# Mixing heads with 64-row tiles and per-row scaled weights in a transformer block kernel

## The chip, the cores and the metric

The kernel runs on one core of one Trainium2 chip. The metric is device time in microseconds (us) of one execution of the whole program. Before the change the median of 3 runs was 904.35 us (901.05 to 905.14).

A core has TensorE (PE in the profile; PEld is its weight load), VectorE (DVE), ScalarE (ACT), GpSimd (POOL) and SyncE (SP, which here only issues DMAs). They run side by side and wait for one another through semaphores.

## The reference, cut to what matters

Eight samples go through a token mixer, an attention block with mixed heads, and a quantised feed-forward part. The change lies in the attention block. Per sample there are 257 rows (256 tokens and one class row), 16 heads of 64 columns:

```python
dots = jnp.einsum('bhid,bhjd->bhij', q, k) * scale
attn = jax.nn.softmax(dots, axis=-1)
attn = jnp.einsum('bhij,hg->bgij', attn, reattn_w)
mean = jnp.mean(attn, axis=1, keepdims=True)
var = jnp.var(attn, axis=1, keepdims=True)
attn = (attn - mean) * jax.lax.rsqrt(var + LN_EPS)
attn = attn * ln_gamma[None, :, None, None] + ln_beta[None, :, None, None]
out = jnp.einsum('bhij,bhjd->bhid', attn, v)
```

So for every pair (i, j) of rows the 16 probabilities of the heads are multiplied by a 16x16 matrix and normalised over the 16 results.

## The kernel before, in words

The order of the work is written out by hand, engine by engine: each engine has a function `iteration(b, ...)` that lists its steps for sample b, and `Stage` objects count semaphore steps. Iterations 1 to 5 are a loop, the others are written out; the iteration of sample b also holds the scores of sample b+1 and the token mixer of sample b+2. All in all there are 8 samples, so each stage below is passed 8 times. Everything named here is fp32.

**Scores** (`scores`, lines 501 to 566, 897 to 928, 1153 to 1216). Heads go in 8 pairs p, two pairs make a group g of 4 heads. For each pair TensorE projects q and k (L534), ScalarE copies them out (L900), TensorE forms the scores (L551, on two tiles of 64 rows, one per head), VectorE takes row maxima (L1192, L1195), and ScalarE writes exponentials and their row sums into `pst` (L917), which has two slots, one for even and one for odd groups. When a group is complete, VectorE adds the class column's exponential to the sums (L1170), takes reciprocals (L1172), forms the class probabilities (L1176) and multiplies the group's 8 blocks of 128x256 exponentials by the reciprocals (`normalise`, L1185): half of them at once, half one pair later.

**Regrouping** (`regroup`, lines 388 to 404). SP waits for each half group's normalised blocks and issues one DMA per head. It takes the 128 partitions (token rows i) of the head's block to 8 partitions of `pg`, 16 blocks of 2 KB to each: partition 32*(h//4) + h%4 + 4*k holds head h of the rows with i%8 = k. `xnt` and `pckt` are written in a permuted order of tokens so that 16 neighbouring partitions make one such row (L894, L1215). ScalarE's exponentials of groups 2 and 3 wait until the DMAs of groups 0 and 1 have left the slot (L913).

**Mixing** (`mix_heads`, lines 597 to 620). The mixing of a sample is 8 steps n = (it, jt, hf), each for 128 columns j and 64 rows i. A step is 8 matmuls with K = 128 (8 rows i by 16 heads), the stationary operand 128x128 from `pg`, and the moving operand `w_mix`, 128x128: block diagonal, a copy of the 16x16 matrix for each of the 8 rows. In fp32 each matmul stands in the trace as two instructions with a weight load each. Then ScalarE squares the result (L938), VectorE sums the squares over the heads (L1220), ScalarE and GpSimd make the inverse root (L946, L948, L1567, L1569; L1250 on VectorE finishes it), and VectorE multiplies PSUM by it into `an` (L1263). `an` has 16 heads one behind another, each of 258 columns, and L1263 goes through it heads innermost, so that neighbouring elements are written 1032 bytes apart. Three PSUM places are used in turn: step n+3 on TensorE waits for L1263 of step n. TensorE does the projections of v (`values`, L640) between the steps.

**After the mixing** of row tile 0 and the class parts (`class_parts`, L1226 to L1236, on VectorE ahead of step 5's end) TensorE turns the next sample's normalised tokens (`mixer_turn`, L497), ScalarE copies them to `xnt` (L894), TensorE multiplies `an` by v (`attend`, L670) with ScalarE copying out (L998, L1006), projects (L685), and starts the next sample's scores. Then come the feed-forward part of row tile 0, `attend` and `project` of row tile 1, the mixer of sample b+2, and the feed-forward part of row tile 1 (`ffn_x`, L1321, then `ffn_out`, `mixer_out` and `ffn_h` on VectorE). Steps 0 to 2 of the next mixing are put in by TensorE at the end (`begin_mixing`).

GpSimd's list (`iteration`, lines 1607 to 1627) is short: the inverse roots, copies, and element-wise parts of the token mixer.

## Time and profile before

| | |
|---|---|
| median of 3 runs | 904.35 us (901.05 to 905.14) |
| the profiled execution's own time | 896.37 us |
| span of its trace, first to last instruction | 894.6 us |
| mean granted TensorE clock in it | 0.933 of full speed |
| busy: PE, DVE, ACT, POOL | 735.4, 683.3, 438.7, 180.2 us |

The span is made of a set-up of some 100 us and eight passes of about 96.5 us that overlap. Times in the rows are us from the span's start; one pass in the middle, from 301.5 to 398.0, is used throughout. "Busy" of an engine is the time in which one of its instructions ran; "idle before" is the time that it stood still ahead of an instruction, with the instruction that ended it. Matmul ends are modelled, so neighbouring matmuls overlap in the rows.

### The profile page before, as it was taken

Reading aid. Unit: us, or ns where it says so; the run is one execution under the profiler, and the core shown is the slowest. Engines: PE = TensorE matmul, PEld = TensorE weight load, DVE = VectorE, ACT = ScalarE, POOL = GpSimd, SP = SyncE. Lnnn points to the kernel's source line nnn. Section 1 sums busy time; section 2 is a strip of 40 time slices with the busy share of each in tenths; the row PEclk is TensorE's granted clock in tenths of the full one; section 3 lists DMA queues with packets and bytes.
Section 4 is the critical chain, followed back from the end, with each engine's and each line's share of the span. In section 5 each row is a group of like instructions: output and inputs, shape, how many; then the busy total and the mean of one; then the engine's idle time right before and its main releaser. Section 6 shows DMA issues by size and latency. Waiting matters only on the chain.

```text
span 894.6 us, 14228 instructions
## 1 busy us (share of the span) xinstructions
PE 735.4 (82%) x4514; PEld 525.0 (59%) x4514; DVE 683.3 (76%) x1442; ACT 438.7 (49%) x1198; POOL 180.2 (20%) x367
## 2 busy tenths in 40 slices
PE   2758689988897989898898889898989889788654
PEld 2435466756574757566675667575766567456421
DVE  2587778788968896888878886889788896869444
ACT  1004536564647355744656355735475464646310
POOL 1207123013300242013301231023201330013000
PEclk9869799999998999999998999899999999989877
DMA  8400400140005000321014000410023000500000
GB/s 305 143 0 22 167 25 1 52 138 7 30 3 161 33 29 0 100 87 35 0 38 150 6 29 0 143 51 29 0 84 104 13 1 19 171 7 7 1 7 5
DMA packets 28102, 49.26 MB, mean 55 GB/s; under 512 B 2715, under 2 KB 9124, under 8 KB 27812
## 3 DMA queue, kind: packets, MB, share of 16 engines
q1 hardware_dynamic: 24340, 45.34, 15.2%
...
q8 instruction: 18, 0.29, 0.1%
...
## 4 chain that ended last, share of the span: by engine, by line
PE 33%; DVE 23%; issue 23%; ACT 8%; POOL 6%; DMA 6%; SPq 1%; POOLq 0%; ACTq 0%; DVEq 0%
PE big L534 5%; PE small L685 5%; PE big L551 5%; DMA pg<-pst 5%; PE small L534 5%; DVE an L1263 4%; PE big L617 4%; DVE pst L1185 3%; ACT pst L917 2%; DVE var L1220 2%; DVE mx L1192 2%; PE small L670 2%; ACT ot L1006 1%; PE big L715 1%; DMA tok_b<-in_tok_b 1%
## 5 line engine op out<-in xcount | busy, mean ns | idle before, releaser
L617 PEld LDWEIGHTS big<-w_mix,pg 128*128 128x128 f32 x1024 | 124.0, 197 | 48.2 <-DVE an L1263 37.4
L617 PE MATMUL big<-w_mix,pg 128*128 128x128 f32 x1024 | 130.9, 285 | 25.2 <-DVE an L1263 23.4
L917 ACT ACTIVATE pst<-big,nb 128x256 f32<-128x256 f32 x256 | 117.9, 474 | 47.2 <-DVE nb L1195 24.0
L1263 DVE TENSOR_TENSOR an<-big,rstd 128x1024 f32<-128x1024 f32 x64 | 131.6, 2057 | 2.8 <-DVE rstd L1250 0.2
L1192 DVE TENSOR_REDUCE mx<-big 128x4 f32<-128x1024 f32 x64 | 78.3, 1223 | 26.4 <-PE big L551 25.8
L938 ACT ACTIVATE sqb<-big 128x1024 f32<-128x1024 f32 x64 | 65.0, 1018 | 58.9 <-PE big L617 58.9
L551 PE MATMUL big<-qk_t 64*128 64x256 f32 x512 | 73.9, 408 | 20.3 <-ACT qk_t L900 20.3
L1220 DVE TENSOR_REDUCE var<-sqb 128x64 f32<-128x1024 f32 x64 | 76.5, 1203 | 0.8 <-ACT sqb L938 0.8
L1185 DVE TENSOR_SCALAR pst<-pst,rr 128x256 f32<-128x256 f32 x256 | 72.8, 349 | 0.0
L551 PEld LDWEIGHTS big<-qk_t 64*128 64x128 f32 x512 | 44.8, 188 | 45.6 <-ACT qk_t L900 27.1
L640 PE MATMUL small<-w_qkv,xnv 128*128 128x512 f32 x128 | 61.7, 605 | 4.0 <-DVE h L1363 4.0
L534 PE MATMUL small<-xnt,w_qkv 128*128 128x256 f32 x256 | 64.6, 396 | 0.0
L670 PE MATMUL small<-an,v 128*64 128x130 f32 (+1 forms) x768 | 55.1, 282 | 10.3 <-ACT ot L1006 8.6
L534 PE MATMUL big<-xnt,w_qkv 128*128 128x256 f32 x256 | 62.9, 389 | 0.7 <-DVE w_mean L1482 0.7
L685 PE MATMUL small<-w_out,ot 128*128 128x256 f32 x256 | 60.6, 391 | 3.1 <-ACT ot L1006 3.1
L685 PEld LDWEIGHTS small<-w_out,ot 128*128 128x128 f32 x256 | 49.0, 194 | 13.4 <-ACT ot L1006 3.9
L670 PEld LDWEIGHTS small<-an,v 128*64 128x64 f32 x768 | 43.7, 136 | 22.2 <-ACT ot L1006 15.0
L534 PEld LDWEIGHTS small<-xnt,w_qkv 128*128 128x128 f32 x256 | 46.6, 192 | 16.1 <-issue 8.3
L534 PEld LDWEIGHTS big<-xnt,w_qkv 128*128 128x128 f32 x256 | 46.7, 190 | 12.6 <-issue 7.2
L917 ACT ACTIVATION_READ_ACCUMULATOR pst<-big,nb 128x1 f32 x256 | 52.5, 205 | 0.0
L900 ACT ACTIVATE qk_t<-small 128x512 f32<-128x512 f32 x32 | 19.4, 605 | 63.2 <-PE small L534 63.2
L1032 ACT ACTIVATE hqt<-small 128x1024 bf16<-128x1024 bf16 (+1 forms) x17 | 16.4, 966 | 68.1 <-PE small L729 68.1
(200 smaller groups left out, 1224.7 us busy)
## 6 DMA issues: line engine op xcount, KB each, us to landing
pg<-pst SPq DMA_DIRECT2D x128, 256.0 KB
...
```

The source lines that it names most:

```text
L534: last = mm(bank[2 * (p % 2) + two][:, 0:T], w_qkv[:, c, two * INNER + p * P:two * INNER + (p + 1) * P], xnt[:, c, :], start=(c == 0), sto ...
L551: last = mm(big[p % 2][:, (j * TT + it) * T:(j * TT + it + 1) * T], qk_t[j * DH:(j + 1) * DH, p % 2, 0, it * P:(it + 1) * P], qk_t[j * DH: ...
L617: last = mm(mix_place(n)[:, i * P:(i + 1) * P], pg[:, hf * (IB // 2) + i, it * T + jt * P:it * T + (jt + 1) * P], w_mix[:], start=True, st ...
L640: last = mm(bank[3][:, :], xnv[:, c, tt * P:(tt + 1) * P], w_qkv[:, c, 2 * INNER + hf * 512:2 * INNER + (hf + 1) * 512], start=(c == 0), s ...
L670: last = mm(o_bank(it, g)[j * DH:(j + 1) * DH, q * T:q * T + n], v[:, jt, h * DH:(h + 1) * DH], an[:, jt, h, cols], start=(jt == 0), stop= ...
L685: mm(dst, ot[:, p, in_ot(it)], w_out[:, p, :], start=(p == 0), stop=False)
L917: last = A(pst[:, g % 2, h % GH, it, :], big[p % 2][:, (j * TT + it) * T:(j * TT + it + 1) * T], ACT.Exp, bias=nb[:, h, it:it + 1], scale= ...
L938: A(sqb[:, n % 2, :], mix_place(n)[:, :], ACT.Square, scale=0.5).then_inc(act_r.sem, 1)
L1185: last = V.tensor_scalar(pst[:, g % 2, j, it, :], pst[:, g % 2, j, it, :], rr[:, h, it:it + 1], None, ALU.mult)
L1192: V.reduce_max(mx[:, hs, :], big[p % 2][:, :].rearrange("p (h t l) -> p h t l", h=2, t=TT), AX)\
L1220: V.reduce_sum(var[:, n % 2, :], sqb[:, n % 2, :].rearrange("p (c g) -> p c g", g=H), AX)\
L1263: V.tensor_tensor(an[:, jt, :, c:c + 64].rearrange("p g c -> p c g"), mix_place(n)[:, :].rearrange("p (c g) -> p c g", g=H), rstd[:, n % 2 ...
```

## The change

- The exponentials are regrouped unscaled, with the total of each row as two more columns (514 instead of 512 per head and row); a head pair's DMAs wait for its totals (`total`) only. `normalise` is gone. VectorE forms the differences `dck`, ScalarE the class exponentials `eck`, and VectorE the totals per pair instead of per group.
- In `pg` head h of row k lies at partition 16*k + h. The order of the tokens is put in by a multiplication with a permutation matrix in `mixer_turn` and undone by another in `turn_class`; these two take the place of transposes by the unit matrix.
- VectorE takes the reciprocal of the regrouped totals (`row_scales`), between `ffn_stats` and `ffn_norm` of row tile 1. It waits for all 16 DMAs. GpSimd then multiplies `w_mix` by it, row by row, into `w_rows`, 4 instructions on 128x512 elements (`scale_weights`), between its step for `ffn_norm` and `mixer_out`. `w_rows` lies in slot 0 of `pst`.
- A mixing step has 30 matmuls instead of 8: with K = 64 (4 rows i by 16 heads), 64 moving columns, and 128 (the first two) or 64 stationary columns. The two halves of K go to two PSUM banks.
- `an` has two heads innermost: VectorE writes pairs of neighbouring elements, and `attend` reads every second element.

```diff
-        w_mix = sb("w_mix", [P, P])
+        w_mix = sb("w_mix", [P, QH * H])
-        pst = sb("pst", [P, 2, GH, TT, T])
+        pst = sb("pst", [P, 2, GH, PW])
+        w_rows = pst[:, 0, :, :].rearrange("p j m -> p (j m)")[:, 0:TT * IB * QH * H]\
+            .rearrange("p (t i x) -> p t i x", t=TT, i=IB)
-        pg = sb("pg", [P, IB, TT * T])
+        pg = sb("pg", [P, IB, PW])
-        an = sb("an", [P, TT, H, AW])
+        an = sb("an", [P, TT, HP, AW, 2])
@@ def rows_of(h):
-    base = h // GH * QG * GH + h % GH
-    return slice(base, base + (QG - 1) * GH + 1, GH)
+    return slice(h, P, H)
@@ regroup, SP
-                        if j % (GH // 2) == 0:
-                            sp.wait_ge(dve_s.sem, dve_s.at(b, (("p", j // (GH // 2)), g)))
                         h = g * GH + j
-                        sp.dma_start(pg[rows_of(h), :, :], pst[:, g % 2, j, :, :])\
+                        if j % 2 == 0:
+                            sp.wait_ge(dve_s.sem, dve_s.at(b, ("tot", h // 2)))
+                        sp.dma_start(pg[rows_of(h), :, 0:SUM + TT], pst[:, g % 2, j, 0:SUM + TT])\
                             .then_inc(s_sh[g % 2][j // 2], 16)
@@ mixer_turn, TensorE
-                        last = nc.tensor.transpose(bank[2][:, c * T + tt * P:c * T + (tt + 1) * P],
-                                                   xn[:, tt, c * P:(c + 1) * P], ident[:])
+                        last = mm(bank[2][:, c * T + tt * P:c * T + (tt + 1) * P],
+                                  xn[:, tt, c * P:(c + 1) * P], to_place[:], start=True, stop=True)
@@ mix_heads, TensorE
+                if jt == 0:
+                    pe.wait_ge(pool_w.sem, pool_w.at(b, (it, hf)))
                 for i in range(IB // 2):
-                    last = mm(mix_place(n)[:, i * P:(i + 1) * P],
-                              pg[:, hf * (IB // 2) + i, it * T + jt * P:it * T + (jt + 1) * P], w_mix[:],
-                              start=True, stop=True)
+                    ib = hf * (IB // 2) + i
+                    for half in ((0, P),) if i == 0 else ((0, 64), (64, P)):
+                        j = slice(it * T + jt * P + half[0], it * T + jt * P + half[1])
+                        for k_hi in range(2):
+                            rows = slice(k_hi * 64, k_hi * 64 + 64)
+                            last = mm(mix_place(n)[half[0]:half[1], k_hi * 512 + i * 64:k_hi * 512 + (i + 1) * 64],
+                                      pg[rows, ib, j], w_rows[rows, it, ib, :], start=True, stop=True)
@@ attend, TensorE
-                                      v[:, jt, h * DH:(h + 1) * DH], an[:, jt, h, cols],
+                                      v[:, jt, h * DH:(h + 1) * DH], an[:, jt, h // 2, cols, h % 2],
@@ mixer_turned, ScalarE
-                A(permuted(xnt[:].rearrange("p c l -> p (c l)")),
-                  bank[2][:, :].rearrange("p (t i k) -> p t i k", i=IB, k=QG), ACT.Copy).then_inc(act_a.sem, 1)
+                A(xnt[:], bank[2][:, :].rearrange("p (c l) -> p c l", c=MC), ACT.Copy).then_inc(act_a.sem, 1)
@@ scores, ScalarE
-                    if p % 2:
-                        act.wait_ge(dve_s.sem, dve_s.at(b, ("d", g)))
-                        hs = slice(g * GH, (g + 1) * GH)
-                        A(eck[:, hs, :], dck[:, hs, :], ACT.Exp).then_inc(act_s.sem, 1)
+                    act.wait_ge(dve_s.sem, dve_s.at(b, ("d", p)))
+                    hs = slice(2 * p, 2 * p + 2)
+                    A(eck[:, hs, :], dck[:, hs, :], ACT.Exp).then_inc(act_s.sem, 1)
@@ scores, VectorE
+                def total(p):
+                    hs = slice(2 * p, 2 * p + 2)
+                    dve.wait_ge(act_s.sem, act_s.at(b, ("eck", p)))
+                    V.tensor_tensor(pst[:, p // 2 % 2, 2 * (p % 2):2 * (p % 2) + 2, SUM:SUM + TT],
+                                    sums[:, hs, :], eck[:, hs, :], ALU.add).then_inc(dve_s.sem, 1)
-                def normalise(g, part):
-                    for j in range(part * GH // 2, (part + 1) * GH // 2):
-                        for it in range(TT):
-                            h = g * GH + j
-                            last = V.tensor_scalar(pst[:, g % 2, j, it, :], pst[:, g % 2, j, it, :],
-                                                   rr[:, h, it:it + 1], None, ALU.mult)
-                    last.then_inc(dve_s.sem, 1)
@@ VectorE
+            def row_scales(b):
+                for s in s_sh[0] + s_sh[1]:
+                    dve.wait_ge(s, 16 * 2 * (NGRP // 2) * (b + 1))
+                if not is_(b, 0):
+                    dve.wait_ge(pool_w.sem, pool_w.at(b - 1, (TT - 1, 1)))
+                V.reciprocal(rg[:], pg[:, :, SUM:SUM + TT].rearrange("p i t -> p t i")).then_inc(dve_w.sem, 1)
@@ mix, VectorE
-                    V.tensor_tensor(an[:, jt, :, c:c + 64].rearrange("p g c -> p c g"),
-                                    mix_place(n)[:, :].rearrange("p (c g) -> p c g", g=H),
-                                    rstd[:, n % 2, :].unsqueeze(2).to_broadcast([P, 64, H]), ALU.mult)\
+                    V.tensor_tensor(an[:, jt, :, c:c + 64, :].rearrange("p a c b -> p c a b"),
+                                    mix_place(n)[:, :].rearrange("p (c a b) -> p c a b", a=HP, b=2),
+                                    rstd[:, n % 2, :].unsqueeze(2).unsqueeze(3).to_broadcast([P, 64, HP, 2]), ALU.mult)\
@@ iteration, VectorE
-                ffn_x(b, ff, P, 1, (dve_o.sem, dve_o.at(b, ("h3", 1))), lambda: ffn_out(b, ff, P, 0))
+                ffn_stats(b, ff, P, 1, (dve_o.sem, dve_o.at(b, ("h3", 1))))
+                if do_scores:
+                    row_scales(b + 1)
+                ffn_norm(b, ff, P, 1)
+                ffn_quant(b, ff, P, 1)
+                ffn_out(b, ff, P, 0)
@@ GpSimd
+            def scale_weights(b):
+                pool.wait_ge(dve_w.sem, dve_w.at(b, "rg"))
+                for it in range(TT):
+                    for hf in range(2):
+                        ibs = slice(hf * (IB // 2), (hf + 1) * (IB // 2))
+                        G.tensor_tensor(w_rows[:, it, ibs, :], w_mix[:].unsqueeze(1).to_broadcast([P, IB // 2, QH * H]),
+                                        rg[:, it, ibs].unsqueeze(2).to_broadcast([P, IB // 2, QH * H]), ALU.mult)\
+                            .then_inc(pool_w.sem, 1)
@@ iteration, GpSimd
                 power(b, ff["pool"], ff["dve"], ve_f, rs_f, P, slice(1, 2), ("ve", 1))
+                if do_scores:
+                    scale_weights(b + 1)
```

## Rows read from the trace of the kernel before

**Rows 1.** Page, part 1: busy time of each engine over the span.
```profile
PE 735.4 (82%) x4514; PEld 525.0 (59%) x4514; DVE 683.3 (76%) x1442; ACT 438.7 (49%) x1198; POOL 180.2 (20%) x367
```
**Rows 2.** Stages of a pass: from:to, length, busy PE PEld DVE ACT POOL, clock, DMA, GB/s.
```profile
313.10:346.70 33.60, 27.90 (x204) 20.14 (x203) 31.72 (x45) 21.96 (x52) 13.40 (x35) 1.00 0.06 20
346.70:353.00 6.30, 6.30 (x33) 4.56 (x31) 1.06 (x4) 0.60 (x1) 0.23 (x2) 1.00 0.00 0
353.00:381.30 28.30, 24.23 (x128) 16.29 (x128) 22.60 (x68) 19.68 (x77) 0.56 (x1) 0.96 0.27 87
381.30:398.00 16.70, 16.44 (x119) 12.68 (x120) 14.97 (x29) 7.19 (x15) 2.83 (x4) 0.97 0.30 104
319.10:338.70 19.60, 16.93 (x103) 12.28 (x103) 18.39 (x29) 11.22 (x24) 7.33 (x22) 1.00 0.11 33
```
**Rows 3.** Groups of instructions: busy us, mean ns of one, idle before and releaser.
```profile
L1263 DVE TENSOR_TENSOR an<-big,rstd 128x1024 f32<-128x1024 f32 x64 | 131.6, 2057 | 2.8 <-DVE rstd L1250 0.2
L617 PE MATMUL big<-w_mix,pg 128*128 128x128 f32 x1024 | 130.9, 285 | 25.2 <-DVE an L1263 23.4 <-DVE qvar L1271 1.8
...
L1338 DVE TENSOR_TENSOR sqb<-big,sqb 128x1024 f32<-128x1024 f32 (+1 forms) x17 | 20.8, 1224 | 1.5
...
L900 ACT ACTIVATE qk_t<-small 128x512 f32<-128x512 f32 x32 | 19.4, 605 | 63.2 <-PE small L534 63.2
...
L1541 POOL TENSOR_TENSOR h<-h,tok_g 128x512 f32<-128x512 f32 x8 | 10.2, 1274 | 18.7 <-DVE h L1105 18.7
...
L894 ACT ACTIVATE xnt<-small 128x512 f32<-128x512 f32 x8 | 8.4, 1056 | 5.9 <-PE small L497 5.8
```
**Rows 4.** Timeline of PE, mixing to scores: start, us, instructions, idle before.
```profile
319.14 2.05 PE L617 MATMUL big<-w_mix,pg 128*128 128x128 f32 x16 [1.87 <-DVE an L1263]
...
338.69 0.66 PE L497 MATMUL small<-ident,xn 128*128 128x128 f32 x4 [0.43 <-DVE ack L1236]
...
343.95 1.16 PE L670 MATMUL small<-an,v 128*64 128x130 f32 x16 [0.51 <-ACT ot L1006]
...
353.00 1.14 PE L551 MATMUL big<-qk_t 64*128 64x256 f32 x8
```
**Rows 5.** Timeline of DVE in the scores: scaling of a half group and of the last.
```profile
363.87 1.13 DVE L1185 TENSOR_SCALAR pst<-pst,rr 128x256 f32<-128x256 f32 x4
...
381.84 2.19 DVE L1185 TENSOR_SCALAR pst<-pst,rr 128x256 f32<-128x256 f32 x8
```
**Rows 6.** Timeline of ACT: first exponential of pairs 4, 5, 6 and 7.
```profile
370.52 0.47 ACT L917 ACTIVATE pst<-big,nb 128x256 f32<-128x256 f32 x1 [1.63 <-DMA pg<-pst]
...
373.29 0.47 ACT L917 ACTIVATE pst<-big,nb 128x256 f32<-128x256 f32 x1 [0.35 <-DMA pg<-pst]
...
376.38 0.47 ACT L917 ACTIVATE pst<-big,nb 128x256 f32<-128x256 f32 x1 [0.57 <-DMA pg<-pst]
...
379.25 0.47 ACT L917 ACTIVATE pst<-big,nb 128x256 f32<-128x256 f32 x1
```
**Rows 7.** Timeline of all engines, feed-forward of row tile 1: POOL and DVE.
```profile
399.48 0.56 POOL L1523 TENSOR_TENSOR rs_f<-ve_f,neg_half 128x1 f32<-128x1 f32 x1
...
400.08 0.41 DVE L1105 TENSOR_SCALAR xn<-h,mv_f,rs_f 128x256 f32<-128x256 f32 x1 [0.81 <-POOL rs_f L1523]
...
402.57 0.48 DVE L1363 SCALAR_TENSOR_TENSOR h<-small,cd,h 128x256 f32<-128x256 f32 x1
...
405.01 0.70 POOL L1523 TENSOR_TENSOR rs_a<-ve_a,neg_half 128x2 f32<-128x2 f32 x1 [4.97 <-DVE ve_a L1098]
```
**Rows 8.** Timeline of all engines: a DVE instruction beside a POOL one.
```profile
341.82 0.20 DVE L1250 SCALAR_TENSOR_TENSOR rstd<-nww,y 128x64 f32<-128x64 f32 x1
...
343.48 1.04 POOL L1518 TENSOR_TENSOR xnv<-xnt,ones 128x512 f32<-128x512 f32 x1
...
343.95 0.65 DVE L1250 SCALAR_TENSOR_TENSOR rstd<-nww,y 128x64 f32<-128x64 f32 x1
```
**Rows 9.** Stages, part of the regrouping of the last groups (columns as in rows 2).
```profile
381.00:384.00 3.00, 2.85 (x13) 1.74 (x13) 2.62 (x12) 2.97 (x7) 0.00 (x0) 0.78 0.52 197
```

More of the change, by code:

```diff
@@ L47 @@
 AW = T + 2
+SUM = TT * T
+PW = SUM + QG
 CQ, ONE = P, P + 1
@@ L82, in rows_of, with place_of @@
 def rows_of(h):
-    base = h // GH * QG * GH + h % GH
-    return slice(base, base + (QG - 1) * GH + 1, GH)
-def head_of(row):
-    return row // (QG * GH) * GH + row % GH
+    return slice(h, P, H)
+def place_of(token):
+    half, k_hi, i, k_lo = token // 64, token // 32 % 2, token // QH % (IB // 2), token % QH
+    return k_hi * 64 + k_lo * IB + half * (IB // 2) + i
 class Stage:
@@ L305, in build @@
         act_s = stage("act_s", [("q", 0)] + [x for p in pairs for x in
-                      ([("q", p + 1)] if p < HP - 1 else []) + [("e", p)] + ([("eck", p // 2)] if p % 2 else [])
-                      ] + ["eq"])
-        finish = ["tot", "r", "pck", ("p", 0)]
+                      ([("q", p + 1)] if p < HP - 1 else []) + [("e", p), ("eck", p)]] + ["eq"])
+        finish = ["r", "pck"]
         dve_s = stage("dve_s", ["sck", "sq", "mq", "nq"]
                       + [x for p in pairs for x in
-                         [("mx", p), ("nb", p)]
-                         + ([("d", p // 2)] if p % 2 else [])
-                         + ([(f, p // 2 - 1) for f in finish] if p and p % 2 == 0 else [])
-                         + ([(("p", 1), p // 2 - 1)] if p > 2 and p % 2 else [])]
-                      + [(f, NGRP - 1) for f in finish + [("p", 1)]] + ["rq", "pq", "pckt"])
+                         [("mx", p), ("nb", p), ("d", p)] + ([("tot", p - 1)] if p else [])
+                         + ([(f, p // 2 - 1) for f in finish] if p and p % 2 == 0 else [])]
+                      + [("tot", HP - 1)] + [(f, NGRP - 1) for f in finish] + ["rq", "pq", "pckt"])
         pool_s = stage("pool_s", ["pcc"])
+        dve_w = stage("dve_w", ["rg"])
+        pool_w = stage("pool_w", [(it, hf) for it in range(TT) for hf in range(2)])
         r_order, sq_order, a_order = [], [("sq", 0), ("ln", 0), ("ex", 0), "qs", "cs", ("sq", 1)], [("v", 0)]
@@ L572, in turn_class @@
                 for it in range(TT):
-                    last = nc.tensor.transpose(bank[2][0:H, it * P:(it + 1) * P], pck[:, it, :], ident[:])
+                    last = mm(bank[2][0:H, it * P:(it + 1) * P], pck[:, it, :], to_token[:], start=True, stop=True)
                 last.then_inc(pe_s.sem, 1)
@@ L916, in scores @@
                             h = 2 * p + j
-                            last = A(pst[:, g % 2, h % GH, it, :],
+                            last = A(pst[:, g % 2, h % GH, it * T:(it + 1) * T],
                                      big[p % 2][:, (j * TT + it) * T:(j * TT + it + 1) * T], ACT.Exp,
@@ L1196, in scores @@
                                            op0=ALU.mult, op1=ALU.min).then_inc(dve_s.sem, 1)
-                    if p % 2:
-                        g = slice(p // 2 * GH, (p // 2 + 1) * GH)
-                        dve.wait_ge(dve_s.sem, dve_s.at(b, ("nb", p)))
-                        V.tensor_tensor(dck[:, g, :], nb[:, g, :], nsck[:, g, :], ALU.subtract)\
-                            .then_inc(dve_s.sem, 1)
-                        if p > 2:
-                            normalise(p // 2 - 1, 1)
-                    elif p:
+                    dve.wait_ge(dve_s.sem, dve_s.at(b, ("nb", p)))
+                    V.tensor_tensor(dck[:, hs, :], nb[:, hs, :], nsck[:, hs, :], ALU.subtract)\
+                        .then_inc(dve_s.sem, 1)
+                    if p:
+                        total(p - 1)
+                    if p and p % 2 == 0:
                         finish_group(p // 2 - 1)
@@ L1207, in scores @@
                         between[p]()
+                total(HP - 1)
                 finish_group(NGRP - 1)
-                normalise(NGRP - 1, 1)
                 dve.wait_ge(act_s.sem, act_s.at(b, "eq"))
@@ L1490, in _ @@
             mixer_y(1)
+            row_scales(0)
             mixer_out(1)
@@ L1649, in _ @@
             mixer_values(1)
+            scale_weights(0)
             mixer_out(1)
@@ L1695 @@
         "w_qkv": chunks(x["L0_attn_w_qkv"]).reshape(P, MC, 3 * INNER),
-        "mix_rep": x["L0_attn_reattn_w"][[head_of(r) for r in range(P)]], "mix16": x["L0_attn_reattn_w"],
+        "mix_rep": x["L0_attn_reattn_w"][[r % H for r in range(P)]], "mix16": x["L0_attn_reattn_w"],
         "gamma": np.repeat(x["L0_attn_ln_gamma"], DH).reshape(HP, P).T,
```

38 lines of the change are left out of this document (20 added, 18 removed).

## The prediction

> **What bounds the kernel now.** I read the page's busy shares first: PE is busy 82% of the span, DVE 76% [rows 1]. These are averages, so the stage table of one pass came next [rows 2]. From 313.1 to 346.7 (mixing, class parts, first products with v) DVE is busy 31.72 of 33.6 us: DVE sets the end there and PE, at 27.90, waits for it. From 346.7 to 353.0 PE is never idle. From 353.0 to 381.3 (scores) PE is busy 24.23 of 28.3, so short waits still decide. From 381.3 to 398.0 PE is busy 16.44 of 16.70. The groups say what binds the mixing [rows 3]: 64 evictions L1263 of 2057 ns are the largest group, and the mixing matmuls' 25.2 us of idle time is ended by L1263 in 23.4. Each pass has 8 of either, so time is won per pass by a shorter eviction while DVE binds, and by shorter matmuls only as far as PE binds next.
>
> **Mixed values with two heads innermost.** L1263 writes 1024 elements, neighbours 1032 bytes apart, in 2.06 us. L1338 handles 1024 elements per partition, one operand in PSUM, and writes without gaps in 1.22 [rows 3]. The new eviction writes in pairs; its bounds are 1.22 (as without gaps) and 2.06 (as now). I take 1.22, since the new order writes neighbours in twos and reads PSUM in order. That is 0.83 (2.057 less 1.224) off each. Five of the eight (steps 0 to 4) lie ahead of the class parts, after which PE goes on without DVE at 338.69 [rows 4]; the other three stand beside the turn, the products with v and the projection, where PE binds. So at most 5 x 0.83 = 4.2 us per pass come off. What is late next is PE: from 319.1 to 338.7, with five mixing steps in it, PE has only 19.6 - 16.93 = 2.67 idle [rows 2], so the gain is at most 2.67 plus what the five steps themselves lose.
>
> **Mixing on four tiles.** A step now is 16 matmul instructions and takes 2.05 [rows 4]. Taking 0.29 for the last one's tail [rows 3], one instruction of 128 columns costs (2.05 - 0.29)/15 = 0.117. The new step has 30 matmuls, 60 instructions of 64 columns. One after another they take 60 x 0.0585 = 3.5, against 16 x 0.117 = 1.87 now. The trace shows tiles in use: the attend matmuls on two column tiles take (1.16 - 0.29)/15 = 0.058 per 130 columns, the scores on two row tiles (1.14 - 0.29)/7 = 0.121 per 256 [rows 4]; both are half the price by columns, so two tiles run at once. Two at once give 1.76 here, four 0.88: these and 3.5 are the bounds. I take 1.3, between two and four, since row pairs and column pairs each halve, and nothing shows four together. The ceiling is then 2.67 + 5 x (1.87 - 1.3) = 5.5, over 4.2, so DVE's 4.2 stands; with two at once it is 2.67 + 0.55 = 3.2. The matmul with the order matrix is 8 instructions in place of 4, +0.47; the copy after it no longer permutes, 1.056 to the 0.605 of L900's plain copy of the same size, -0.45 [rows 3]: nothing. Moving the class values into pairs and the plain `pckt` copy are nothing, small and beside PE. The mixing stage: **-4.0** (4.2 less 0.2 for joints; bounds -2.7 and -4.2).
>
> **Scores without the scaling.** L1185 goes: 8 instructions, 2.2 us per group, some 9 per pass [rows 5]. DVE binds here only through the regrouping. Pair 0's two DMAs now leave after its totals, about 360.6, instead of after the scaling that ends at 363.87 + 1.13 = 365.0: over 4 us earlier. The exponentials of pairs 4, 5 and 6 wait 1.63, 0.35 and 0.57 for these DMAs [rows 6], 2.55 together. Next late is PE with the next pair's scores, at a pitch of some 3 us (370.52, 373.29, 376.38, 379.25). The bounds are 0 and -2.55; I take **-1.2**, about half, as the exponentials that start earlier soon meet that pitch. The single `dck`, `eck` and total per pair instead of per group add 4 x 3 short instructions; DVE, with 22.60 of 28.3 less 9, covers them, and ScalarE, 19.68 of 28.3, its four [rows 2]; bare they would cost 12 x 0.2 (L1250 alone, [rows 8]) = 2.4 at most, a third of it on the chain. On SP the 16 DMAs and their order stay; each pair is issued earlier, and behind a waiting pair stand only the later ones. At 381.84 DVE no longer scales the last group [rows 5], but from there PE is nearly full, so this gives nothing.
>
> **Row totals and weights per row.** `row_scales` is one reciprocal of 16 values per row on DVE, about 0.2 by L1250 alone [rows 8]: **+0.2**. Behind its wait for the 16 DMAs stand the norm, feed-forward part and mixer of DVE, on which all engines wait. The last DMAs now land before 385, so with four microseconds' earlier leave there is no wait near 399.5, where POOL's root comes [rows 7]. `scale_weights` is four POOL instructions of 512 elements: 1.04 (L1518, [rows 8]) to 1.27 (L1541, [rows 3]) each, 4.2 to 5.1 together, into the 4.97 us in which POOL now stands idle until 405.01 [rows 7]. PE's first step waits for the first quarter alone. But DVE works alongside: L1105, L1363 and others [rows 7]. What this costs is in one pair of rows: L1250 takes 0.20 alone and 0.65 beside L1518, ending (344.60) as POOL's ends (344.52) [rows 8]; each of four instructions can so hold DVE up to 1.0. Bounds 0 and +4.0; I take **+2.0**, as some of DVE's work there is PSUM reads and not all meets POOL.
>
> [...]
>
> **Sum.** -4.0 - 1.2 + 0.2 + 2.0 = -3.0 per pass; 8 x -3.0 = -24. The profiled execution's own time is 896.37, so 872; it lies 8.0 below the median of 904.35, and against the median that is **880**. All unknowns at their good ends: (-4.2 - 2.55 + 0.2 + 0) x 8 = -52, 852; at their bad ends, two tiles at once: (-2.7 + 0 + 0.2 + 4.0 + 0.8 for the bare instructions) x 8 = +18, 923. All on one side is unlikely; the likeliest case's own range is 858 to 900.
>
> **Rivals.**
> *A, slower: the regrouping becomes the bound.* In `pg` a head's 8 destination partitions are now 16 apart instead of 4. Should neighbouring transfer engines then meet at one place, a pair's DMAs would run at half speed. Today the flow is 197 GB/s [rows 9]; two heads are 2 x 128 x 2048 bytes = 0.52 MB, 2.66 us, so 5.3 at half speed, more than PE's pitch of 3. From the end of scaling to the released exponential of pair 4 pass 370.52 - 365.0 = 5.5 today [rows 5, 6], 2.9 of it ahead of the flow; so the flow begins near 360.6 + 2.9 = 363.5 and pair 3 lands at 363.5 + 4 x 5.3 = 384.7. Pair 7's exponentials, which need its slot, move there from 379.25: +5.4 in place of -1.2. The last pair lands at 405.9, where `row_scales`, now near 399.5, would stand at 404.9: +1.0. That is 6.6 + 1.0 on top of -3.0, +4.6 per pass, or +3.6 if PE's waits cover 1.0: 933 to 941, say 938. It decides from 4.4 us per pair (0.6 of today's rate). Against it: today's sources have 16 neighbouring partitions per engine and flow at this rate, but reading, and in turns.
> By the Trainium skill ("SBUF — State Buffer", "Door 1: The DMA port swizzle") bits 2 to 4 and 6 of the partition number choose the port, so partitions 16k + h reach only four ports, where 4k reached eight. By that rule rival A holds, and the time would be 938; no row here has such destinations, and it gives A the second chance.
> *B, slower: the four tiles take turns.* 3.5 per step instead of 1.87 makes PE late by 5 x 1.63 - 2.67 = 5.5 instead of 4.0 early: +6.5 per pass, 956. It decides from about 2.4 per step. Against: both pairings halve in rows 4.
> *C: the change doesn't do what it says.* If writes in pairs cost what single ones do, the mixing gains nothing: 0 - 1.2 + 0.2 + 2.0 = +1.0, 912.
> The Trainium skill ("Vector Engine (DVE) Microarchitecture Reference", "5.2 Measured stream behaviour on trn2") says that pairs of adjacent words on an 8-byte boundary stream at full rate; no row here shows it, and by it C would fall.
>
> **How the numbers follow.** The forecast has 0.58, A 0.22, B 0.07, C 0.05. The remaining 0.08 is a clock that falls: it is 1.00 in the mixing and 0.78 from 381 to 384 [rows 2, 9], a mean of the two levels 2.4 and 1.2 GHz; I have no price for it. The range 857 to 940 holds the forecast, C and most of A, and leaves out B. A measurement of this kernel can tell about 0.5%, 4.5 us, from no change. The forecast case gives faster 0.55 and same 0.03 (its end near 900); the rest adds 0.03 to faster and 0.05 to same; slower is A, B and nearly all of C: 0.34.
>
> **What would show each step.** In the changed profile L1263 near 1220 ns, and the wait before the mixing matmuls ended by another instruction than it; a step's matmuls span about 1.3; class parts come some 4 us earlier relative to step 3's start. L1185 gone and L917 no longer waiting for DMA; regrouping near 200 GB/s, near 100 if A. Four POOL instructions of 1.0 to 1.3 each, with DVE instructions beside them longer than [rows 7]. Wrong if steps span over 2.4, if L1263 stays near 2, or if exponentials or `row_scales` wait for DMAs.

## Result and the profile after

The changed kernel takes 963.75 us (median of 4 runs, 956.55 to 972.57) against 902.7 for the kernel before (median of 4 runs, 898.25 to 905.14). The run at 972.57 fell in a slower state of the chip, and the ratio of the other runs is 1.066 (95% interval 1.055 to 1.076). The forecast was 880, the range 857 to 940. The profiled execution took 958.95 us, its span 957.2, at a mean granted clock of 0.879 (before: 0.933).

Part 1 of the page after, which answers to [rows 1]: DVE is busy 79 us less, PE about as long as before, POOL 32 us more; the span has grown by 63. The busy shares have fallen: the time went into waits.

```profile
PE 740.5 (77%) x7378; PEld 505.3 (53%) x7378; DVE 604.6 (63%) x1258; ACT 437.3 (46%) x1230; POOL 212.4 (22%) x399
```

Groups of instructions after (busy, mean ns, idle before and what ended it), which answer to [rows 3]:

```profile
L926 ACT ACTIVATE pst<-big,nb 128x256 f32<-128x256 f32 x256 | 117.7, 473 | 83.0 <-DMA pg<-pst 55.5 <-DVE nb L1197 24.9 <-DVE mx L1194 2.5
L628 PE MATMUL big<-pst,pg 64*64 64x64 f32 (+1 forms) x3840 | 99.9, 242 | 23.2 <-DVE an L1271 17.9 <-POOL pst L1619 3.2 <-DVE sqb L1342 1.2
...
L1271 DVE TENSOR_TENSOR an<-big,rstd 128x1024 f32<-128x1024 f32 x64 | 78.4, 1225 | 2.7 <-DVE rstd L1258 0.2
...
L1619 POOL TENSOR_TENSOR pst<-w_mix,rg 128x512 f32<-128x512 f32 x32 | 33.0, 1059 | 16.4 <-DVE rg L1223 16.4
```

The eviction L1271 takes 1225 ns, a nanosecond above what the prediction took (L1338's). The scaling L1619 lies between its bounds. The first row is the loss: exponentials wait 55.5 us for the regrouping, where the kernel before has 21.7:

```profile
L917 ACT ACTIVATE pst<-big,nb 128x256 f32<-128x256 f32 x256 | 117.9, 474 | 47.2 <-DVE nb L1195 24.0 <-DMA pg<-pst 21.7 <-DVE dck L1200 0.8
```

ACT's timeline of one pass (start, us, idle before) shows where, with the first exponentials of pairs 4, 5, 6 and 7, in answer to [rows 6]. Pair 4 no longer waits for a transfer. Pairs 5 to 7 wait 7.22 us together, where pairs 4 to 6 waited 2.55:

```profile
397.32 0.47 ACT L926 ACTIVATE pst<-big,nb 128x256 f32<-128x256 f32 x1 [0.56 <-DVE nb L1197]
...
401.85 0.47 ACT L926 ACTIVATE pst<-big,nb 128x256 f32<-128x256 f32 x1 [2.02 <-DMA pg<-pst]
...
407.50 0.47 ACT L926 ACTIVATE pst<-big,nb 128x256 f32<-128x256 f32 x1 [3.14 <-DMA pg<-pst]
...
412.43 0.47 ACT L926 ACTIVATE pst<-big,nb 128x256 f32<-128x256 f32 x1 [2.06 <-DMA pg<-pst]
```

The DMAs do leave earlier: SP issues the first of a pass 7.7 us behind the first score products (380.9), where it was 12.0 before (353.0). SP's timeline, after and then before:

```profile
388.57 27.36 SPq L406 DMA_DIRECT2D pg<-pst  x16
```
```profile
365.03 21.45 SPq L403 DMA_DIRECT2D pg<-pst  x16
```

Stages of that pass (columns as in [rows 2]): mixing to the last eviction, up to the scores, scores, their end, and a stretch of the regrouping:

```profile
447.40:479.80 32.40, 26.59 (x471) 17.89 (x468) 26.56 (x45) 20.76 (x51) 13.18 (x33) 0.95 0.08 24
479.80:487.00 7.20, 7.20 (x36) 5.36 (x34) 1.09 (x5) 1.21 (x3) 0.45 (x3) 1.00 0.00 0
380.90:409.20 28.30, 22.89 (x121) 16.16 (x120) 17.55 (x51) 17.25 (x68) 0.56 (x1) 0.91 0.37 70
409.20:418.00 8.80, 5.86 (x17) 2.13 (x18) 1.54 (x7) 5.59 (x17) 1.40 (x2) 0.51 0.55 105
...
402.00:408.00 6.00, 2.08 (x8) 1.20 (x8) 3.20 (x8) 2.86 (x13) 0.00 (x0) 0.68 0.54 99
```

The regrouping flows at 99 to 105 GB/s where [rows 9] had 197, with the transfer engines as busy (DMA share 0.54 against 0.52): each packet takes twice as long. While PE waits (2.08 us busy of 6.00) its granted clock falls, and 409.2 to 418 runs at 0.51, so near the lower level of 1.2 GHz throughout.

Where a pass gained and lost, worked out from the starts in the timelines (us, means of the third to the seventh of the seven stretches from one sample's first score products, L551 before, to the next's; each row starts where the row above it ends; the kernels e1 to e17 are told below):

| from ... to | before | after | e1 | e4 | e13 | e6 | e17 |
|---|---|---|---|---|---|---|---|
| first scores ... pair 7's exponentials | 26.4 | 31.5 | 25.0 | 25.0 | 25.0 | 26.6 | 25.0 |
| ... mixer's first products | 3.9 | 4.8 | 4.1 | 4.6 | 4.7 | 3.9 | 4.5 |
| ... norm of row tile 1 | 17.4 | 17.6 | 17.4 | 17.7 | 18.1 | 17.7 | 17.4 |
| ... its gate products | 2.9 | 5.1 | 5.4 | 5.4 | 5.1 | 2.9 | 3.6 |
| ... mixing step 0 | 1.7 | 2.5 | 2.6 | 2.6 | 2.6 | 1.7 | 1.8 |
| ... first eviction | 8.8 | 10.0 | 9.7 | 10.1 | 8.0 | 8.8 | 8.7 |
| ... turn of the next tokens | 22.6 | 19.2 | 19.5 | 18.9 | 18.8 | 18.5 | 18.7 |
| ... next scores | 14.3 | 14.5 | 14.5 | 14.5 | 14.5 | 14.3 | 14.5 |
| pass | 97.9 | 105.1 | 98.1 | 98.8 | 96.8 | 94.4 | 94.2 |

After against before: +5.1 in the scores and +0.9 behind them, +2.2 and +0.8 in the feed-forward part, +1.2 up to the first eviction, -3.4 in the mixing, +0.4 in the rest: +7.2 per pass, some 58 of the 61 us in 8 passes.

### The profile page after: what moved, and what is told of

It reads as the page before. It is cut to its first block, busy times and chain, and to the rows that moved or that the text cites. A ratio compares the mean times of both kernels' runs of the same rounds, so it can differ in the third digit from the quotient of the medians.

```text
span 957.2 us, 19947 instructions
## 1 busy us (share of the span) xinstructions
PE 740.5 (77%) x7378; PEld 505.3 (53%) x7378; DVE 604.6 (63%) x1258; ACT 437.3 (46%) x1230; POOL 212.4 (22%) x399
## 4 chain that ended last, share of the span: by engine, by line
PE 34%; issue 19%; DVE 19%; DMA 17%; ACT 7%; POOL 4%; SPq 1%; DVEq 0%; POOLq 0%; ACTq 0%
DMA pg<-pst 15%; PE big L537 4%; PE small L537 4%; PE big L554 4%; PE small L695 4%; PE big L628 4%; DVE var L1227 2%; PE small L680 2%; PE big L725 2%; PE small L650 2%; ACT ot L1014 2%; ACT pst L926 2%; DMA tok_b<-in_tok_b 1%; PE small L746 1%; DVE mx L1194 1%
## 5 line engine op out<-in xcount | busy, mean ns | idle before, releaser
L926 ACT ACTIVATE pst<-big,nb 128x256 f32<-128x256 f32 x256 | 117.7, 473 | 83.0 <-DMA pg<-pst 55.5
L628 PE MATMUL big<-pst,pg 64*64 64x64 f32 (+1 forms) x3840 | 99.9, 242 | 23.2 <-DVE an L1271 17.9
L628 PEld LDWEIGHTS big<-pst,pg 64*64 64x64 f32 (+1 forms) x3840 | 86.7, 152 | 58.4 <-DVE an L1271 33.0
L554 PE MATMUL big<-qk_t 64*128 64x256 f32 x512 | 78.3, 427 | 24.4 <-ACT qk_t L909 24.4
L1271 DVE TENSOR_TENSOR an<-big,rstd 128x1024 f32<-128x1024 f32 x64 | 78.4, 1225 | 2.7 <-DVE rstd L1258 0.2
L554 PEld LDWEIGHTS big<-qk_t 64*128 64x128 f32 x512 | 47.1, 198 | 50.0 <-ACT qk_t L909 28.8
L650 PE MATMUL small<-w_qkv,xnv 128*128 128x512 f32 x128 | 65.0, 632 | 6.5 <-DVE h L1371 4.8
L680 PEld LDWEIGHTS small<-an,v 128*64 128x64 f32 x768 | 45.4, 135 | 18.6 <-ACT ot L1014 14.3
L1014 ACT ACTIVATE ot<-small,obias,gamma 128x129 f32<-128x129 f32 (+1 forms) x96 | 38.8, 455 | 25.2 <-PE small L680 24.1
L710 PE MATMUL big<-ident_bf,xq 128*128 128x128 bf16 (+1 forms) x34 | 6.0, 273 | 56.9 <-DVE xq L1320 23.8
## 6 DMA issues: line engine op xcount, KB each, us to landing
an<-in_up_t ACTq DMA_DIRECT2D x1, 1024.0 KB, 10.1
```

What stands on the lines that cost most here:

```text
L554: last = mm(big[p % 2][:, (j * TT + it) * T:(j * TT + it + 1) * T], qk_t[j * DH:(j + 1) * DH, p % 2, 0, it * P:(it + 1) * P], qk_t[j * DH: ...
L628: last = mm(mix_place(n)[half[0]:half[1], k_hi * 512 + i * 64:k_hi * 512 + (i + 1) * 64], pg[rows, ib, j], w_rows[rows, it, ib, :], start= ...
L650: last = mm(bank[3][:, :], xnv[:, c, tt * P:(tt + 1) * P], w_qkv[:, c, 2 * INNER + hf * 512:2 * INNER + (hf + 1) * 512], start=(c == 0), s ...
L680: last = mm(o_bank(it, g)[j * DH:(j + 1) * DH, q * T:q * T + n], v[:, jt, h * DH:(h + 1) * DH], an[:, jt, h // 2, cols, h % 2], start=(jt ...
L926: last = A(pst[:, g % 2, h % GH, it * T:(it + 1) * T], big[p % 2][:, (j * TT + it) * T:(j * TT + it + 1) * T], ACT.Exp, bias=nb[:, h, it:i ...
L1014: last = A(ot[:, p, dst], o_bank(it, g)[:, q * T:q * T + n], ACT.Identity, bias=obias[:, p:p + 1], scale=gamma[:, p:p + 1])
```

## The experiments

**What halves the flow.** e1 puts a head's rows 4 partitions apart in the changed kernel, e2 puts them 16 apart in the kernel before, e3 takes the two columns of totals out of the transfers, e4 finds other places for the changed kernel.

```diff
# e1, on the changed kernel
-    return slice(h, P, H)
+    base = h // GH * QG * GH + h % GH
+    return slice(base, base + (QG - 1) * GH + 1, GH)
# e2, on the kernel before
-    base = h // GH * QG * GH + h % GH
-    return slice(base, base + (QG - 1) * GH + 1, GH)
+    return slice(h, P, H)
# e3, on the changed kernel
-    sp.dma_start(pg[rows_of(h), :, 0:SUM + TT], pst[:, g % 2, j, 0:SUM + TT])
+    sp.dma_start(pg[rows_of(h), :, 0:SUM], pst[:, g % 2, j, 0:SUM])
# e4, on the changed kernel
-    return slice(h, P, H)
+    return slice(16 + h, 16 + h + 85, 12)
...
+    for a in range(2):
+        sp.dma_start(pg[112 * a + j:112 * a + j + 13:4, :, 0:SUM + TT],
+                     pst[64 * a:64 * a + 64, g % 2, j, 0:SUM + TT])
```

> The changed kernel with each head's 8 rows of pg put 4 partitions apart again, as before the change (the products then meet other heads' weights; all instructions keep their sizes). Theory P (the 16-partition step of the destination halves the flow): the regroup flows at about 197 GB/s instead of 102, a pass's transfers take about 25 us instead of 42, no exponential waits for them, and the 6.5 us that the scores lost per pass return with 1 us or so more: 963.75 - 8 x 6.5 = 912 or less, down to the 880 forecast. Rival S (the rows of 2056 bytes, 2080 apart, instead of 2048 halve the flow): 102 GB/s and 955 to 970 us. Rival C (the lower clock and the longer PE program are what costs): time within 10 us of 964.

> The kernel before with one thing changed: head h of row k at partition 16k + h of pg (and the mixing weights' rows in that order). Packets stay 2048 bytes. Theory P: the flow falls from 197 to about 102 GB/s, a pass's transfers take 42 us, exponentials of pairs 4 to 7 wait, and each pass gets 6 to 8 us longer (its DMAs also leave 4 us later than in the changed kernel, so step 0 of the mixing may wait too): 902.7 + 8 x 7 = 950 to 965. Rivals S and C: 197 GB/s and 903 us.

> The changed kernel with the totals left out of the regrouping (packets of 2048 bytes instead of 2056; the row scales are taken of other numbers). Theory P: flow still about 102 GB/s, 955 to 970 us. Rival S: 197 GB/s and 880 to 912 us.

> The changed kernel with another order in pg that keeps 4 rows by 16 heads in each half: heads 0 to 11 at partitions 16 + h + 12k, heads 12 to 15 at 0 to 15 and 112 to 127, 4 apart, by two DMAs of 4 rows each. Theory P, with places that differ in bits 2 to 4 or 6 of the partition number: the first 12 heads flow at about 197 GB/s (1.33 us each), the last four take about 2.6 each as only four transfer engines work: 16 + 10.5 = 26.5 us and some gaps, about 30 in all instead of 42; no wait of the exponentials; 963.75 - 8 x 7.5 (the 6.5 and 1 of clock) = 904 or less, down to 880. Rival (any step other than 4 halves the flow, or another cause): 955 to 970.

Measured: e1 896.05 us (0.9946 of before, 0.991 to 0.998), e2 987.79 (1.0986, 1.094 to 1.103), e3 953.09 (one run), e4 897.59 (0.9964, 0.994 to 0.999). e2 lies above the 950 to 965 that were expected, e3 just below its 955 to 970. Windows amid the regrouping of e1, of e2 and of e4 (e4's second one holds the heads with two DMAs of 4 rows):

```profile
372.00:378.00 6.00, 3.23 (x20) 1.27 (x17) 3.05 (x12) 5.62 (x22) 0.25 (x2) 1.00 0.51 168
```
```profile
412.00:418.00 6.00, 2.47 (x12) 1.52 (x10) 2.91 (x9) 2.52 (x10) 0.00 (x0) 0.50 0.53 103
```
```profile
372.00:378.00 6.00, 2.79 (x17) 1.12 (x14) 3.67 (x10) 5.08 (x23) 0.00 (x0) 0.94 0.51 172
380.00:390.00 10.00, 9.82 (x89) 7.51 (x88) 7.44 (x12) 5.89 (x13) 2.72 (x4) 0.96 0.27 94
```

The step of 16 decides, in either kernel; packets of 2048 or 2056 bytes make no difference (e3 flows at 104 GB/s). Steps of 4 and 12 flow alike, 16 at little more than half. So either it counts which partitions are written together, or distance matters only from somewhere between 12 and 16 on; no run separates the two. The Trainium skill ("SBUF — State Buffer", "Door 1: The DMA port swizzle") maps partitions to ports by bits 2 to 4 and 6 of their number; by its map eight rows 16 apart reach four ports, with steps of 4 or 12 eight, which is the first reading. The flows of all four runs agree with it. e2, at 10% slower, is the dearest: there the DMAs also leave after the scaling, and pair 7's exponentials start 35.6 us behind the first scores, against 26.4 before; step 0 waits for no transfer even so. e4 is some 62 us faster than the changed kernel (ratios 0.996 and 1.066). In it no exponential waits for a transfer; the group's idle time is VectorE's alone:

```profile
L944 ACT ACTIVATE pst<-big,nb 128x256 f32<-128x256 f32 x256 | 117.7, 473 | 32.5 <-DVE nb L1215 32.5
```

But e1 and e4 should have come to 880 by the prediction's other terms, and are 16 and 18 above it.

**POOL beside VectorE.** The timeline of the changed kernel, all engines, where `scale_weights` runs; L1105, [rows 7], is L1113 now:

```profile
434.28 0.35 DVE L1223 RECIPROCAL rg<-pg 128x32 f32<-128x32 f32 x1 [0.21 <-issue]
434.80 4.13 POOL L1619 TENSOR_TENSOR pst<-w_mix,rg 128x512 f32<-128x512 f32 x4
434.86 1.12 DVE L1113 TENSOR_SCALAR xn<-h,mv_f,rs_f 128x256 f32<-128x256 f32 x1 [0.23 <-POOL rs_f L1537]
...
436.95 1.08 DVE L1317 TENSOR_SCALAR xn<-xn,sx 128x256 f32<-128x256 f32 x1
438.07 1.01 DVE L1320 TENSOR_SCALAR xq<-xn 128x256 bf16<-128x256 f32 x1
...
439.14 0.40 PE L710 MATMUL big<-ident_bf,xq 128*128 128x128 bf16 x2 [3.02 <-DVE cg L1322]
```

Before, the first of the three TENSOR_SCALARs took 0.41 (L1105, [rows 7]), and the other two 0.35 and 0.29:

```profile
401.46 0.35 DVE L1309 TENSOR_SCALAR xn<-xn,sx 128x256 f32<-128x256 f32 x1
401.84 0.29 DVE L1312 TENSOR_SCALAR xq<-xn 128x256 bf16<-128x256 f32 x1
```

So the three are held for some 0.7 us each, 2.2 together, and PE stands still for 3.02 ahead of the next products, against 0.87 before. What follows for its clock is plain in e1's windows, where nothing waits for a transfer: 0.87 and then 0.50 of full speed, where before it was 1.00 throughout (the last row is the kernel before). It does not fall each time: between the gate products and step 0 it is 0.50 to 0.62 in four of e1's five passes and 1.00 in one.

```profile
395.00:400.90 5.90, 2.01 (x14) 1.36 (x14) 5.33 (x13) 0.38 (x1) 4.43 (x5) 0.87 0.00 0
400.90:404.00 3.10, 3.09 (x7) 0.91 (x6) 1.69 (x8) 1.47 (x2) 0.70 (x1) 0.50 0.15 48
```
```profile
403.00:405.00 2.00, 2.00 (x11) 1.15 (x12) 1.82 (x8) 0.89 (x1) 0.00 (x0) 1.00 0.19 66
```

e5 takes the scaling out of e4, e7 moves it:

```diff
# e5
-    pg[rows, ib, j], w_rows[rows, it, ib, :]
+    pg[rows, ib, j], w_mix[rows, :]
...
-                    scale_weights(b + 1)
# e7, GpSimd
-                    scale_weights(b + 1)
+                    pool.wait_ge(ff["dve"].sem, ff["dve"].at(b, ("q2", 1)))
+                    scale_weights(b + 1, [0])
-                    mixer_out(b + 2)
+                    mixer_out(b + 2, lambda: scale_weights(b + 1, [1]))
```

> e4 with the scaling of the weights left out (the mixing reads the one unscaled copy; nothing is divided by the totals). Theory K (the four POOL instructions hold three DVE instructions of the feed-forward part for 2.2 us in all, PE stands idle longer for it, and its clock then falls for the next matmuls): norm to gate matmuls 2.9 us instead of 5.3, gate to first mixing step 1.8 instead of 2.3 to 3.1, first mixing step to first eviction 8.8 instead of 9.9 to 10.7: 4 to 4.5 us per pass, 897.6 - 8 x 4.2 = 864 (858 to 870). Rival L (the lower clock there has another cause, as the longer PE program): the 2.3 alone, 897.6 - 18 = 880. Rival N (hidden): within 5 us of 898.

> e4 with the same four POOL instructions later: the two for row tile 0 wait until DVE has written the quantised rows, the two for row tile 1 come behind POOL's root for the mixer. Nothing is left out. Theory K: as without the scaling, 858 to 872. Rival L: 878 to 885. Rival W (the first mixing step now waits for its weights, or the mixer's root comes late): 890 to 900.

Measured: e5 882.26 (0.980, 0.974 to 0.987), e7 895.07 (0.991, 0.988 to 0.995). Both missed theory K's number; e5 met rival L's, e7 rival W's. In both, norm to gate is 2.9 us and gate to mixing 1.8, at a clock of 1.00 in every pass, as K said: the held instructions and the clock behind them are real, some 3 us per pass. But the 2 us more up to the first eviction stayed in e5, so they had another cause (rival L). e5's mixing also grew, to 21.9 us in the passes behind a loop's branch, against 17.5 in those without one: in one of the former PE waits 3.32 us for VectorE, and its clock is 0.50 from 409.8 to 418.3. In e7 the way to the first eviction became longer (12 us). That was not POOL being late with weights or an inverse root, as W had it: two other instructions of VectorE were now held, by 1.6 us together. They have one element per partition and two tensor operands, and took 0.96 and 0.97 us, against 0.15 and 0.16 in e4. L1343, with one tensor operand, was not held:

```profile
405.67 2.04 POOL L1640 TENSOR_TENSOR pst<-w_mix,rg 128x512 f32<-128x512 f32 x2 [2.17 <-DVE cg L1341]
405.69 0.15 DVE L1343 TENSOR_SCALAR cg_half<-cg 128x1 f32<-128x1 f32 x1
405.76 0.96 DVE L1344 TENSOR_TENSOR cu<-am,w_mean 128x1 f32<-128x1 f32 x1
...
406.76 0.97 DVE L1346 TENSOR_TENSOR cgu<-cg_half,cu 128x1 f32<-128x1 f32 x1
```

**The loops' branches.** DVE's timeline at the loop's branch, after and then before:

```profile
450.12 0.69 DVE L1366 TENSOR_SCALAR hq<-sqb 128x1024 bf16<-128x1024 f32 x1
453.09 0.23 DVE L1258 SCALAR_TENSOR_TENSOR rstd<-nww,y 128x64 f32<-128x64 f32 x1 [2.28 <-issue]
```
```profile
412.21 0.69 DVE L1358 TENSOR_SCALAR hq<-sqb 128x1024 bf16<-128x1024 f32 x1
413.11 0.23 DVE L1250 SCALAR_TENSOR_TENSOR rstd<-nww,y 128x64 f32<-128x64 f32 x1 [0.21 <-POOL nww L1569]
```

VectorE stands still for 2.28 us after, held by nothing that the profile shows, and for 0.21 before. (The branch itself stands in the trace, not in this view: from its start to the next instruction of any kind lie 2.77 and 0.31 us.) The branch of TensorE's loop, as it turns, takes 3.4 to 3.7 us in the trace after, 0.2 before. Part 3 of the page counts the instruction fetches (queue, kind: packets, MB), after and before:

```profile
q8 instruction: 66, 1.08, 0.5%
q14 instruction: 37, 0.30, 0.1%
```
```profile
q8 instruction: 18, 0.29, 0.1%
q14 instruction: 16, 0.13, 0.0%
```

Before, no fetch falls between 295.7 and 706.0 us, while the loop turns; after, q8 fetches 8 to 9 times in every pass and q14 some five times. TensorE's loop has grown from 1176 to 1890 instructions in the trace. The Trainium skill ("Runtime: NRT & Kernel Launch", "Instruction fetch mechanics") says that a taken branch to instructions no longer held waits for a fetch; the trace agrees, with VectorE's 2.77 us and the fetches beside it. To see it on the clock of the whole, loops were written out: e9 VectorE's (on e4), e15 TensorE's, e13 both; e12 and e16 the same on the changed kernel; e10 and e11 with POOL's scaling moved once more.

```diff
# e9, e12 (VectorE); e15 (TensorE); e13, e16 (both)
-            with dve.Fori(1, B - 2) as b:
+            for b in range(1, B - 2):
# e10, e11: e9 and e13, and on GpSimd
-                    scale_weights(b + 1)
+                    pool.wait_ge(ff["dve"].sem, ff["dve"].at(b, ("q2", 1)))
+                    scale_weights(b + 1, [(0, 0), (0, 1)])
...
                     newton(b, n)
+                    if n < 2:
+                        scale_weights(b, [(1, n)])
```

> e4 with VectorE's loop over samples written out (only VectorE's; same instructions, same order). In all kernels made from the changed one VectorE stands still for 2.8 us at the loop's branch, in the kernel before 0.3, with an instruction fetch of its own beside it; the passes without a branch show 8.2 to 8.6 us from the first mixing step to the first eviction, those with one 10 to 10.9. Theory F (the branch waits for a fetch): without the branch 8.2 to 8.8 in every pass, PE waits less and its clock holds: 2.4 to 4 us in each of 4 or 5 passes, 897.6 - 14 = 884 (878 to 888). Rival G (it is PE's longer loop that is fetched anew): 893 to 900.

> e9 with the weights scaled later: the two POOL instructions for row tile 0 when VectorE has written the quantised rows, those for row tile 1 behind POOL's part of mixing steps 0 and 1. Theory K: norm to gate matmuls 2.9 us instead of 5.3 and no lower clock behind it, 3 us in each of 7 passes: e9 less 21, 863 (855 to 870). Rival: POOL's later instructions hold the inverse roots of the mixing, as in e7: 875 to 885.

> e10 with TensorE's loop written out too. Theory F with VectorE alone: within 4 us of e10. Rival G (TensorE's program, fetched anew in each pass, costs time by itself): 6 to 15 us faster than e10.

> The changed kernel with VectorE's loop written out and nothing else. Theory F: 10 to 16 us off 963.75, 948 to 954. Rival G: 958 to 966.

> e4 with TensorE's loop alone written out. Theory F2: VectorE's branch still holds the first eviction (10.5 us behind the first mixing step); 892 to 900. Rival (TensorE's loop alone was the cause): 877 to 887.

> e4 with TensorE's and VectorE's loops both written out. Theory F2 (each loop's branch makes its engine wait some 2.5 us for instructions, side by side; either alone is enough to lose the time): from the first mixing step to the turn 26 us in every pass (7.6 + 18.4) as in the pass without a branch, instead of 29.5; 3.5 us in each of 4 to 5 passes, 897.6 - 16 = 882 (877 to 887). Rival (the branches are not on the path): 893 to 900.

> The changed kernel with TensorE's and VectorE's loops written out. Theory F2: 3 to 4 us in each of 4 to 5 passes off 963.75: 944 to 952. Rival: 956 to 964.

Measured: e9 899.48 (0.999, 0.996 to 1.003), e15 904.95 (one run), e13 886.98 (0.982, 0.976 to 0.989); e10 892.21 and e11 884.16; e12 957.62 (1.067, 1.061 to 1.074) and e16 947.74 (1.051, 1.046 to 1.057). e9 missed: VectorE's wait was gone (first eviction 7.7 us behind step 0), and TensorE's took its place, as PE's timeline of e9 shows, eight short products behind its branch:

```profile
516.09 0.62 PE L757 MATMUL small<-ident_bf,hq 128*128 128x128 bf16 x8
519.84 2.14 PE L646 MATMUL big<-pst,pg 64*128 64x64 f32 x60 [3.13 <-issue]
```

The two waits lie side by side, so taking out either alone gives nothing (e9; e12, which missed its 948 to 954; e15, a single run) and both give 10.6 us (e4 to e13), or some 13 on the changed kernel (e16, ratios 1.051 and 1.066). That settles it for what the branches cost. Why VectorE's loop, with 291 instructions per pass against 302 before, is fetched anew is open: that its place in the program decides was not tried. e10 and e11 missed because POOL, in the moved order, again held VectorE (10.3 to 10.4 us to the first eviction, against 8.0 in e13): besides the two of e7, the last instruction ahead of the first eviction, here e11's, takes 1.05 us, against 0.22 in e13. Their difference of 8 us is TensorE's branch.

```profile
416.17 1.05 DVE L1277 SCALAR_TENSOR_TENSOR rstd<-nww,y 128x64 f32<-128x64 f32 x1 [0.21 <-POOL nww L1602]
```

**Which part of the mixing gained.** e6 is the kernel before with two heads innermost; e8 is e7 with the old order.

```diff
# e6, on the kernel before (e8 is the reverse, on e7)
-        an = sb("an", [P, TT, H, AW])
+        an = sb("an", [P, TT, HP, AW, 2])
...
```

> The kernel before with two heads innermost in the mixed values and nothing else of the change. By the prediction's working the eviction falls to 1.22 us and PE, whose mixing step still takes 2.05, is the next bound: 2.7 us per pass of PE's idle time come back, 901.2 - 8 x 2.7 = 880; if DVE still binds, 4.2 and 868. Rival (the gain needs the four tiles): 895 to 901.

> e7 with the mixed values' order of before (one head behind another, single elements 1032 bytes apart). Theory: evictions 2.06 us again, the mixing 4.2 to 5 us longer per pass: 8 x 4.2 = 34 to 40 us slower than e7. Rival (the mixing gained by the four tiles, not by the evictions): within 10 us of e7.

Measured: e6 873.5 (0.971, 0.964 to 0.978), e8 914.8, 20 above e7. Groups of e6, and of e8:

```profile
L618 PE MATMUL big<-w_mix,pg 128*128 128x128 f32 x1024 | 124.8, 277 | 7.9 <-DVE an L1264 7.9
...
L1264 DVE TENSOR_TENSOR an<-big,rstd 128x1024 f32<-128x1024 f32 x64 | 78.4, 1224 | 2.7 <-DVE rstd L1251 0.2
```
```profile
L1289 DVE TENSOR_TENSOR an<-big,rstd 128x1024 f32<-128x1024 f32 x64 | 131.5, 2055 | 2.8 <-DVE rstd L1276 0.2
```

The evictions make the gain: e6 has 4.1 us of it per pass without any tile. My lower figure for e6 (2.7) counted PE's idle time from 319.1 on and left out the 1.87 us ahead of it in [rows 4]; together 4.5, enough for VectorE's 4.2. e8's loss is smaller than the 34 to 40 us expected; why is not shown. e7's mixing was already at 21.5 us from the first eviction to the turn, against 18.9 in e4, and e8's is at 23.1.

**The scaling at another place.** e14 and e17 keep e13 and put the reciprocals and the scaling beside VectorE's work out of PSUM (L1131 of the changed kernel and what follows); e14 also gives the slow places to heads 0 to 3.

```diff
# e17
-                    mixer_y(b + 2)
+                    mixer_y(b + 2, lambda: row_scales(b + 1))
...
+                    pool.wait_ge(dve_a.sem, dve_a.at(b + 2, "t"))
+                    scale_weights(b + 1, [(0, 0), (0, 1), (1, 0)])
...
+                    pool.wait_ge(ff["dve"].sem, ff["dve"].at(b, ("q2", 1)))
+                    scale_weights(b + 1, [(1, 1)])
```

> e13 with the two slow places given to heads 0 to 3, the reciprocals of the totals taken ahead of the mixer's reciprocal, and POOL's scaling beside that reciprocal, which reads PSUM (its last instruction waits until VectorE's next one, with two operands in SBUF, is done). Theory K: no DVE instruction is held, norm to gate matmuls 2.9 us and the clock stays up: passes of 92 to 93 us against 94.4 of e6; 855 to 864. Rival (transfers land too late for it, or the scaling holds others): 870 to 885.

> e13 with the reciprocals of the totals behind the mixer's reciprocal, three of POOL's four scalings behind VectorE's next instruction (where VectorE works out of PSUM), the fourth when the quantised rows are written. Theory K: pair 7's exponentials at 25.0 as in e13, norm to gate 2.9 us, gate to mixing 1.8, to the first eviction 8.4, to the turn 17.5 to 19: passes of 92.5 to 94 us, 862 to 873, a little under e6's 873.5. Rival (POOL late for the norm's root, or transfers late for the reciprocal): 875 to 887.

Measured: e14 930.34 (1.034, 1.026 to 1.042), e17 870.19 (0.965, 0.961 to 0.970). e14 missed: its first pairs now took twice as long, so that the exponentials waited for transfers again (line waited for, us, times, longest); behind the norm it went as said (2.9 and 1.8 us).

```profile
ACT pst L944 <- DMA pg<-pst: 57.3, 21, 6.0
```

e17 came to the time expected, though norm to gate is 3.6 us there and not 2.9. e17 and e6 both beat the kernel before by some 3%. Their intervals overlap: the rest of the change, with all that is mended in e17, is worth at most a few us beyond the two innermost heads.

## Why the prediction was wrong

- **Failed: "Pair 0's two DMAs now leave ... over 4 us earlier", priced at -1.2 with today's flow.** The leave is 4.4 us earlier, but the flow halves with rows 16 apart. Pair 7's exponentials came 5.1 us later per pass, 6.3 off the forecast's -1.2; that is most of the 10.2 us between its -3.0 per pass and the measured +7.2. This was rival A, whose +5.4 for that place was right; e1, e2 and e4 show it. I gave it 0.22 on the ground that today's sources have 16 neighbouring partitions per engine and flow at 197 GB/s. That evidence was about reading; nothing in the trace wrote to such partitions, and a missing row is no row against.
- **Rival A's own time (938) was too low**, and with it the range, mostly by the two terms below. Its 1.0 for `row_scales` did not come: that waits for no transfer in the middle passes.
- **Not in the sum: the loops' branches.** I counted 60 instructions per step for their columns, not for their place. Writing both loops out takes some 13 us off the changed kernel (e16).
- **Not in the sum: the clock behind a wait.** It was priced at nothing with 0.08 for its chance. Behind PE's wait of 3.02 ahead of the feed-forward products, two of the table's five passes take 3.53 us from the gate products to step 0, at a granted clock of 0.50, and three take 1.83 at 1.00: nearly all of the +0.8 there. The +0.9 behind the scores is not shown to be the clock's: it is at 0.50 there after, but at 0.50 to 0.57 before as well.
- **Right: the scaling on POOL, +2.0.** Measured +2.2 of held DVE instructions, by the mechanism of [rows 8]; the size was a choice between 0 and 4.0. Instructions with one tensor operand (L1113, L1317, L1320) were held as well, not only those with two. The Trainium skill ("SBUF — State Buffer", "Who interferes with whom") names `tensor_scalar` among the forms that can take both ports; the trace agrees, with the 0.7 us that each of these was held.
- **Right: the evictions, 1.22, and the mixing stage, -4.0.** It is 1225 ns, and -3.4 in the changed kernel, -4.1 in e6. C fell.
- **Right: the four tiles.** A step takes 1.41 us at full clock (60 instructions from 461.08, shown below), near the 1.3 taken, against 2.05; B fell. It gave nothing beyond what e6 has without them: PE waits for VectorE instead (17.9 us for L1271).
- **Right in e4: -1.2 for the exponentials** once the flow is back: 25.0 against 26.4, -1.4; the size was about the middle of 0 and -2.55.
- `row_scales` was 0.35, not 0.2.

PE's timeline after, three steps behind a wait at a lower clock (0.84 from 443.5 to 448.3), then one step at full clock:

```profile
443.54 4.74 PE L628 MATMUL big<-pst,pg 64*128 64x64 f32 x180
...
461.08 1.41 PE L628 MATMUL big<-pst,pg 64*128 64x64 f32 x60
```
